# FFN down projection in two column halves, in a decoder layer on eight cores

**Profile.** How to read it: one execution, slowest core, us unless ns; L and a number is a source line. 1 busy time by engine, 2 the same in 40 slices (tenths; PEclk the granted TensorE clock), 3 DMA queues, 4 the chain that set the end, 5 groups by cost and what they waited for, 6 DMA issues and landing times.

```text
span 174.4 us, 3136 instructions; the slowest of 8 cores (172.7 to 174.4 us)
## 1 busy us (share of the span) xinstructions
PE 144.2 (83%) x837; PEld 111.4 (64%) x837; DVE 113.0 (65%) x214; ACT 91.1 (52%) x251; POOL 87.1 (50%) x95
## 2 busy tenths in 40 slices
PE   0199877995997499799999999995998797999850
PEld 0198776983885188557776887351678645888730
DVE  0008645869999989974999971459886452454452
ACT  1115546769997459965774600128667633144701
POOL 7914039932488799999799990222447000000000
PEclk9999999999699969999999999999699999999998
DMA  4799999999300200000000000399999900000001
GB/s 108 220 308 332 291 310 320 285 351 219 89 0 0 60 6 2 0 4 0 0 0 0 4 2 0 112 309 319 277 338 249 359 2 4 0 0 0 0 0 60
DMA packets 6752, 21.53 MB, mean 123 GB/s; under 512 B 3248, under 2 KB 3504, under 8 KB 5840
## 3 DMA queue, kind: packets, MB, share of 16 engines
q1 hardware_dynamic: 5152, 10.23, 20.5%
q0 software_dynamic: 864, 11.01, 20.0%
q10 hardware_dynamic: 720, 0.09, 0.4%
HBM read 21.07 MB, written 0.26 MB: 122 GB/s over the span
## 4 chain that ended last, share of the span: by engine, by line
PE 67%; DVE 13%; issue 6%; ACT 6%; DMA 4%; POOL 2%; DVEq 0%; SPq 0%; ACTq 0%; POOLq 0%
PE bank L1059 9%; PE bank L1276 8%; PE bank L1034 7%; PE bank L973 4%; PE bank L1068 4%; PE bank L1126 4%; PE bank L1230 4%; DMA win<-in_w_in 4%; DVE state L744 3%; PE bank L1014 3%; PE bank L1297 3%; PE bank L993 3%; PE bank L1216 3%; PE bank L1208 3%; PE bank L1258 2%
## 5 line engine op out<-in xcount | busy, mean ns | idle before, releaser
L368 POOL TENSOR_TENSOR prod<-state,c_all 128x512 f32<-128x512 f32 x31 | 40.4, 1318 | 11.3 <-DVE state L744 11.3
L497 ACT ACTIVATE decay<-dt,neg_a 128x126 f32<-128x126 f32 x128 | 39.0, 388 | 7.5 <-DVE state L744 6.9
L744 DVE TENSOR_TENSOR_SCAN state<-decay,bank 128x512 f32<-128x512 f32 x32 | 37.9, 1207 | 2.6 <-PE bank L1034 2.3
L1059 PEld LDWEIGHTS bank<-prod,ident 128*128 128x128 f32 x168 | 21.5, 200 | 1.8 <-issue 1.5
L1059 PE MATMUL bank<-prod,ident 128*128 128x128 f32 x168 | 22.5, 283 | 0.0
L1034 PE MATMUL bank<-diag_hi,du_t 128*128 128x512 f32 x32 | 16.9, 528 | 4.4 <-DVE state L744 3.0
L973 PE MATMUL bank<-xt,win 128*128 128x128 f32 x64 | 10.0, 326 | 7.9 <-DMA win<-in_w_in 7.9
L665 DVE SCALAR_TENSOR_TENSOR xs<-bank,cw,xs 128x126 f32<-128x126 f32 (+2 forms) x24 | 6.9, 341 | 14.0 <-ACT xs L440 13.4
L375 POOL TENSOR_TENSOR prod<-prod 128x512 f32<-128x512 f32 x11 | 14.3, 1296 | 1.6
L973 PEld LDWEIGHTS bank<-xt,win 128*128 128x128 f32 x64 | 9.6, 239 | 7.9 <-issue 7.9
L1034 PE MATMUL bank<-diag_lo,du_t 128*128 128x512 f32 x32 | 13.1, 409 | 0.0
(11 more groups left out here) (167 smaller groups left out, 294.9 us busy)
## 6 DMA issues: line engine op xcount, KB each, us to landing
win<-in_w_in SPq DMA_DIRECT2D x8, 512.0 KB, 11.6
gw<-in_gate_w POOLq DMA_DIRECT2D x2, 1792.0 KB, 17.9
uw<-in_up_w POOLq DMA_DIRECT2D x2, 1792.0 KB, 13.7
dw<-in_down_w POOLq DMA_DIRECT2D x2, 1792.0 KB, 21.2
wout<-in_w_out SPq DMA_DIRECT2D x1, 2048.0 KB, 16.6
gs_bc<-in_gate_s SPq DMA_DIRECT2D x1, 896.0 KB, 15.6
c<-in_ctx SPq DMA_DIRECT2D x4, 128.0 KB, 3.7
xt<-in_x_t SPq DMA_DIRECT2D x1, 256.0 KB, 3.1
```

The costliest lines, as they stand in the source:

```text
L368: pool.tensor_tensor(prod[:, q % PRING, :, b * L:(b + 1) * L], state[:, u % SRING, :, :], c_all[:, h * GH:(h + 1) * GH, b * L:(b + 1) * L] ...
L497: ins = act.activation(decay[:, q % DRING, :, n, 1:L], dt[:, d, :].rearrange("p (b l) -> p b l", b=BC)[:, :, 1:L], ACT.Exp, scale=neg_a[:, ...
L744: dve.tensor_tensor_scan(state[:, u % SRING, :, :].rearrange("p n l -> p (n l)"), decay[:, q % DRING, b, :, :].rearrange("p n l -> p (n l) ...
L1059: mm = pe.matmul(to, ident[:, :], prod[:, q % PRING, n, :], start=False, stop=(h == NH - 1 and n == left - 1))
```

**Starting point.**

- time, median of 3: 176.88 us (176.85 to 191.31)
- profiled execution, its own time: 175.91 us
- its span, slowest core: 174.4 us (cores 172.7 to 174.4 us)
- granted TensorE clock, mean of the cores: 0.966 to 0.994 of full speed
- PE busy in 155 to 160 us, of 5.00 us: 5.00 us
- PE busy in 160 to 165 us, of 5.00 us: 4.46 us
- PE busy in 165 to 168 us, of 3.00 us: 2.92 us
- DVE busy in 168 to 171 us, of 3.00 us: 2.26 us

**Computes.**

```python
gate_w = gate_t * gate_s[:, None]; up_w = up_t * up_s[:, None]; down_w = down_t * down_s[:, None]
hidden = silu(x @ gate_w.T) * (x @ up_w.T)      # 1024 x 1792
x = layernorm(x + hidden @ down_w.T)            # 1024 x 512
```

**Modification.** The down projection goes to two banks, columns 0 to 255 in one and 256 to 511 in the other. For the last two groups all matmuls of the first half are issued ahead of all of the second. The transposes of group 2 come ahead of the last gate and up, and the high and low parts of group 2 ahead of silu and product of the last group; the table load of ScalarE comes after the last high parts. Half of group 1's projection comes ahead of the last transposes, half behind them. Scale, residual, statistics, norm and store run in halves.

```diff
--- before.py
+++ after.py
@@ -31,6 +31,7 @@
 UNITS = DUOS * BC
 FF = 1792
 FC = FF // P
+HALVES = [slice(0, 256), slice(256, 512)]
 FGROUPS = [(0, 512), (512, 512), (1024, 512), (1536, 256)]
 TILES = KC * BC
 DRING, SRING, PRING, QRING = 3, 4, 4, 4
@@ -95,7 +96,8 @@
 
 
         drive_ps, sum_ps, att_ps, prep_ps = [bank[0], bank[1], bank[3]], [bank[2], bank[4]], bank[5:7], bank[7]
-        c_ps, out_ps, down_ps = sum_ps, prep_ps, bank[4]
+        c_ps, out_ps = sum_ps, prep_ps
+        down_ps = [bank[4], bank[7]]
 
 
         ident, ones = sb("ident", [P, P]), sb("ones", [P, P])
@@ -287,9 +289,10 @@
             sp.wait_ge(att_full, len(ATT))
             load("gs", gs_bc[:, :], gate_s.partition_broadcast(P))
             load("ds", ds_bc[:, :], down_s.partition_broadcast(P))
-            sp.wait_ge(y3_done, 1)
-            sp.dma_start(out, y3[:, :]).then_inc(stored, 16)
-            sp.wait_ge(stored, 16)
+            for h, some in enumerate(HALVES):
+                sp.wait_ge(y3_done, h + 1)
+                sp.dma_start(out[:, some], y3[:, some]).then_inc(stored, 16)
+            sp.wait_ge(stored, 16 * len(HALVES))
 
         @block.gpsimd
         def _(pool):
@@ -642,11 +645,13 @@
                 ins.then_inc(hid_t_hi, 1)
 
             for n in range(len(FGROUPS)):
+                if n == len(FGROUPS) - 1:
+                    hidden_high(n - 1)
                 ffn_silu(n)
-                if n >= 1:
+                if 1 <= n < len(FGROUPS) - 1:
                     hidden_high(n - 1)
+            hidden_high(len(FGROUPS) - 1)
             act.preload_act_table_set(LOG_EXP)
-            hidden_high(len(FGROUPS) - 1)
             inverse_root(rstd[:, :], mv[:, 1:2], eps_ln[:, :], 2)
 
         @block.vector
@@ -948,20 +953,25 @@
 
             for n in range(len(FGROUPS)):
                 gate_scaled(n)
+                if n == len(FGROUPS) - 1:
+                    hidden_low(n - 1)
                 hidden(n)
-                if n >= 1:
+                if 1 <= n < len(FGROUPS) - 1:
                     hidden_low(n - 1)
             hidden_low(len(FGROUPS) - 1)
 
-            dve.wait_ge(down_full, 1)
-            dve.tensor_tensor(r3[:, :], down_ps[:, :], ds_bc[:, :], ALU.mult).then_inc(r3_step, 1)
-            dve.wait_ge(r3_step, 2)
-            dve.tensor_tensor(r3[:, :], r3[:, :], u2[:, :], ALU.add).then_inc(r3_step, 1)
-            dve.wait_ge(r3_step, 3)
-            dve.bn_stats(bn[:, 0, :], r3[:, :]).then_inc(ln_step, 1)
+            for h, some in enumerate(HALVES):
+                dve.wait_ge(down_full, h + 1)
+                dve.tensor_tensor(r3[:, some], down_ps[h][:, some], ds_bc[:, some], ALU.mult).then_inc(r3_step, 1)
+                dve.wait_ge(r3_step, 2 + 2 * h)
+                dve.tensor_tensor(r3[:, some], r3[:, some], u2[:, some], ALU.add).then_inc(r3_step, 1)
+                dve.wait_ge(r3_step, 3 + 2 * h)
+                ins = dve.bn_stats(bn[:, h, :], r3[:, some])
+            ins.then_inc(ln_step, 1)
             dve.wait_ge(ln_step, 5)
-            dve.bn_aggr(mv[:, :], bn[:, 0, :]).then_inc(ln_step, 1)
-            layernorm(2, y3[:, :], r3[:, :], y3_done)
+            dve.bn_aggr(mv[:, :], bn[:, 0:2, :].rearrange("p c k -> p (c k)")).then_inc(ln_step, 1)
+            for some in HALVES:
+                layernorm(2, y3[:, some], r3[:, some], y3_done)
 
         @block.tensor
         def _(pe):
@@ -1255,7 +1265,7 @@
 
             pe.wait_ge(q_sub, TILES)
             for _ in range(WARM):
-                pe.matmul(down_ps[:, :], ones[:, :], x1[:, :], start=True, stop=True)
+                pe.matmul(down_ps[0][:, :], ones[:, :], x1[:, :], start=True, stop=True)
             pe.wait_ge(x2_done, 1)
             for k in range(KC):
                 mm = pe.transpose(prep_ps[:, k * P:(k + 1) * P], u2[:, k * P:(k + 1) * P], ident[:, :])
@@ -1287,28 +1297,35 @@
                                       ident[:, :])
                 mm.then_inc(hid_t_full, 1)
 
-            def project_down(n):
+            def project_down(n, halves, part_of=(0, 1)):
                 f0, w = FGROUPS[n]
                 pe.wait_ge(hid_t_lo, n + 1)
                 if n == 0:
                     need(pe, "dw")
-                for f in range(f0 // P, (f0 + w) // P):
+                first, end = (f0 + w * part_of[0] // 2) // P, (f0 + w * (part_of[-1] + 1) // 2) // P
+                for f in range(first, end):
                     for part in (hid_hi, hid_lo):
-                        mm = pe.matmul(down_ps[:, :], part[:, f, :], dw[:, f, :],
-                                       start=(f == 0 and part is hid_hi), stop=(f == FC - 1 and part is hid_lo))
+                        for h in halves:
+                            mm = pe.matmul(down_ps[h][:, HALVES[h]], part[:, f, :], dw[:, f, HALVES[h]],
+                                           start=(f == 0 and part is hid_hi), stop=(f == FC - 1 and part is hid_lo))
                 if n == len(FGROUPS) - 1:
                     mm.then_inc(down_full, 1)
 
             last = len(FGROUPS) - 1
             for n in range(len(FGROUPS)):
+                if n == last:
+                    hidden_by_channel(n - 1)
                 gate_and_up(n)
-                if n >= 1:
+                if 1 <= n < last:
                     hidden_by_channel(n - 1)
-                if n >= 2:
-                    project_down(n - 2)
+                if 2 <= n < last:
+                    project_down(n - 2, (0, 1))
+            project_down(last - 2, (0, 1), (0,))
             hidden_by_channel(last)
-            project_down(last - 1)
-            project_down(last)
+            project_down(last - 2, (0, 1), (1,))
+            for h in (0, 1):
+                project_down(last - 1, (h,))
+                project_down(last, (h,))
 
 
 def lay_out(a, core):
```

**Estimate beforehand.** TensorE was taken to bound the last stage until the down projection ends, then a serial VectorE and ScalarE chain closed by the store. Later projection end, tail, norm and store netted minus 0.5 us, give or take 0.4: 176.3 us, range 175.6 to 177.0.

**Outcome.** New time over old: 0.9944, so faster.

The kernel after took 176.01 us (median of 21 runs, 175.43 to 177.43); the kernel before, beside it, 177.18 us (21 runs). The ratio is 0.9944, 95% interval 0.9923 to 0.9964: about 1.0 us faster (0.6 to 1.4), which lies inside the band of 2% and is clear of noise. The medians are of all executions; the ratio and its interval leave out those in which the chip ran in a slower state, such as the 185.56 and 191.31 us of the kernel before. The profiled execution after took 175.67 us, its slowest core's span was 174.1 us against 174.4 us.

A forecast was written before the change was run, and what follows sets the result against it.

The forecast's parts named there:

- the overlap: Tail after the down projection: aggregation comes 1.8 us after TensorE's end instead of 2.4, a gain of 0.6 us.
- the end of the projection: Last stage on TensorE: the down projection ends 0.1 to 0.3 us later than before the change.
- The narrower matmuls: Down projection on TensorE: 56 matmuls of 256 columns cost about 0.3 us more than 28 of 512.
- The idle time in front of the last transposes: TensorE idles some 0.6 us while the last transposes wait behind group 2's low part of 1.14 us on VectorE.
- the hold of 0.2 us: Tail: the first half's three operations take 1.6 us against 1.43 us head start; second half starts about 0.2 us late.
- The halved norm: Last norm, run in two halves: loses 0.1 us to a second gap.
- The store: Final store: its second half moves half of the bytes behind a fixed latency, a gain of 0.2 to 0.3 us.
- The way to slower: Last groups: transposes wait longer, the last low part holds the first half, both halves end late together; kernel takes 177.6 us.

**Why the prediction was right, and which terms were off.**

The main cause: the scaling, residual and statistics of the first 256 columns run on VectorE while TensorE still multiplies for the second 256. From the end of the down projection to the aggregation the kernel before took 2.50 us, the one after 1.69: 0.80 us less, where the whole gain is 0.77 us (28.57 against 27.80 us from the first gate matmul to the end of the span; these and the sums below are medians over the eight cores of one traced execution of each kernel). With nothing changed but both column halves finishing together, that stretch took 2.96 us and the kernel was 1.27 us slower by the traces, with a ratio to before of 1.0024 (0.9992 to 1.0056) against 0.9944 (0.9923 to 0.9964) with the halves apart. So the overlap is worth 1.27 us, and 0.47 us of it (2.96 against 2.50) pays for six short operations in the place of three long ones.

1. The forecast of the direction and of the mechanism held: 0.5 us less was forecast, 0.77 us less shown by the traces, 1.0 us (0.6 to 1.4) by the timed runs (176.3 us was forecast, 176.01 measured). Some luck is in that, as the misses of the terms partly cancelled: the gain of the overlap and that at the end of the projection were forecast 0.2 us too small each, that of norm and store together 0.2 us too large.

2. The end of the projection was forecast 0.1 to 0.3 us later and came 0.03 us sooner; two terms were too large. The narrower matmuls were put at 0.3 us more: a pair of 256 columns advances by 0.239 us, one of 512 columns by 0.228, and there are 28. That rate was right, but the last narrow matmul also ends sooner after its start, 0.28 against 0.39 us. With the turns moved up and the projection left whole it took 21.88 us, with the halves 22.10, so the narrowing cost 0.22 us. The idle time in front of the last transposes was put at 0.6 us, by its likeness to the 0.55 us ahead of the last twelve matmuls in the kernel before; it was 0.33 us. The forecast let the last group's product on VectorE wait for the low parts of group 2; but the product does not depend on them and started at 163.51 us, 0.09 us before they ended, where an operation that waits for the one before it starts 0.10 us after. That accounts for about 0.2 us of the miss, an estimate from these two gaps; the rest stays open. So the turns paid 0.25 us and the narrowing took 0.22 back.

3. The overlap was put at 0.6 us and was 0.80: the step that failed in the tail is the hold of 0.2 us. The first half's three operations were to take 1.6 us, 0.2 us more than the head start of 1.43, and so hold the second half. They were apart by 0.53 us as forecast where each needs the one before (167.08, 167.61, 168.14 us), but the second half's multiply needs none of them and started 0.38 us after the first half's statistics did, before those ended. The hold was 0.01 us at most: the multiply came 0.11 us after the last matmul's end, 0.10 in the kernel before. The head start only just sufficed: with both halves finished together, VectorE started that multiply 0.35 us after the statistics, 0.03 us sooner. The length of the operations agreed: 0.42 us at 256 columns, 0.69 at 512. The Trainium skill, "VectorE: DVE Perf Modes", section "The TRN2 errata — SBUF-src ops pay a fixed extra latency per instruction", gives (N + 151) / 0.96 ns for an fp32 addition of two tensors; an estimate by that page is 424 ns and 691 ns. The trace agrees with both: the residual additions took 426 and 694 ns, and the multiplies, which read one operand from PSUM, 425 and 692. By the two measured lengths some 0.16 us of each operation does not shrink with its width (twice 0.425 less 0.692, an estimate), so halves only pay where they are hidden: six halved operations in the open took 2.96 us (169.33 to 172.29), three whole ones 2.39 us (168.03 to 170.42).

4. The halved norm was to lose 0.1 us to a second gap; it lost 0.18 (0.73 against 0.55 us) and there was no gap: the second half started 0.09 us before the first ended, but each half took 0.41 us. The aggregation of twice as many statistics cost another 0.03. The store was to gain 0.2 to 0.3 us and gained 0.15 from the end of the norm: half the bytes landed sooner, 1.8 us after issue for 128 KB against 2.0 to 2.1 for 256 KB, but the second half was issued 0.20 us after the norm's end (171.84 to 172.04 us), where the whole store had been issued after 0.07 (171.94 to 172.01), as the first half's issue was still under way. Together they brought nothing: with the norm and the store whole, and all else as in the kernel after, the sum is 27.75 us against 27.80.

5. The way to slower, that the first half is held by the last low parts, did not come about, but by little. The parts were complete at 166.03 us and the weight load that needs them started at 166.22. It is what happens without the turns moved up: with the old order of turns and the column halves kept, that load started 0.11 us after the parts were complete (166.89 to 167.00 us), so about 0.08 us was to spare, an estimate. In that kernel the matmul started 0.51 us after the one before it instead of 0.12, the projection ended 0.63 us later than before, and only 0.12 us of the gain was left. Turns alone gave 0.24 us, the split alone 0.12, both 0.77: the remaining 0.41 us is the two working together, which is about the 0.39 us that the one matmul no longer loses. The timed ratios of the two parts alone, 0.9987 (0.9960 to 1.0015) and 0.9990 (0.9968 to 1.0012), each hold 1; their sizes rest on one traced execution each, in which the eight cores agree within 0.14 us.

6. Two banks were taken for the halves, so that the multiply at 167.08 us read one while TensorE wrote the other. The Trainium skill, "PSUM — Partial Sum Buffer", section "PSUM bank collisions raise a hardware error", says that VectorE and TensorE must not use one bank in the same partitions at the same time; one bank for both halves was not tried, so no run here shows it.

**What to carry to other kernels.**

Where a matmul chain ends in a serial chain of element-wise work, finish one column half early by about as much time as the half's operations take, here 1.43 us of matmuls for 1.44 us of VectorE work (167.08 to 168.52 us). Halves that are not hidden cost more than the whole, by the fixed part of every operation; so halve only what runs under something. Halving the last operation and the store behind it brought nothing here: the issue of the first half's store held up that of the second. Ask what the early half now needs sooner: here the last low parts were needed 2.08 us before the end of the projection (166.33 to 168.41 us) and not 1.07 us (166.86 to 167.93), and without the reordering that has them ready most of the gain was lost.

**What the runs showed of the hardware.**

- VectorE operations that wait on the semaphore of the one before start some 0.10 us after it ended (167.08 + 0.42 to 167.61). An operation that needs nothing starts 0.08 to 0.09 us before the end of the one ahead: the product at 163.51 us with the low parts running until 163.60, the second half of the norm, and the multiply at 170.73 us with the statistics running until 170.81 where both halves finished together. A dependence on one's own engine thus cost about 0.19 us a step.
- The second of two stores from one queue was issued 0.44 us after the first (171.60 us; the issues themselves took 0.35 and 0.38 us). So the last store was issued later after the aggregation than the whole one before the change, 1.93 against 1.59 us, and its shorter landing made up for most of that.
